# A fused attention and expert block on eight cores: one product of the query stage in plain fp32 with its fold moved, and cross attention with exponentials kept in PSUM

## The chip, the cores and the metric

The kernel runs on the 8 cores of one Trainium2 chip. Each core takes 16 of the 128 sequences, and no core talks to another. The metric is device time in microseconds (us) of the slowest core; smaller is better.

## The reference

Three residual sublayers work on x (128 sequences of 32 rows, 256 columns): latent cross attention, a slot attention, and a mixture of experts. The change touches the first alone. For each of 16 heads it computes, with `n` the layer-normalised rows and `c` a context of 257 rows by 64:

```python
q_hk = (n @ Wq.T).reshape(B, S, 16, 128)
q_big = rope(einsum('bshk,hkq->bshq', q_hk, w_kc_q))        # 192 columns a head
scores = einsum(q_big @ W_qr, rope(c) @ W_kr)               # 257 keys
attn = softmax(scores)
x = x + (attn @ rope(c) @ w_kc_kv) @ Wo.T
```

## The kernel before, in words

A core has 512 query rows (16 batches of 32). The kernel has four blocks, one after the other with a barrier between: `make_queries`, `attend`, `slot_attention` and `experts`. Each engine's order of work is written out by hand and held together by semaphores.

**The query stage** (`make_queries`) loops over heads. `over_heads` runs steps t from -3 to 15, and `at(o)` is head t+o. In one step PE makes `q_ps` of head t+3 (L69 to L71: three fp32r products for each of two column halves, from weights and rows split into a high and a low part), then `big_ps` of head t+2 (L69 to L71 again, two output halves of 96 rows, three products each, from the split `wkq` and the split `q`), and at odd t the queries of the head pair (L316, plain fp32, two heads side by side in the array). At t in `FOLD_AT`, which is (-3, -1), PE also folds `W_qr` with `W_kr` (L300), from the buffer `fold_w`. ACT copies `q_ps` to `q_high` (L195), copies `big_ps` to `crossed` (L200), copies the finished queries (L204), and rounds the next head's `wq` and `wkq` to their high parts (L217, head t+7). POOL first rotates the keys of half of the first context (L399 to L405), and then, in each step, multiplies `crossed` of head t+2 by the sines (L248) and makes the low parts of `wq` and `wkq` (L254, for heads 4 to 15, so in 12 steps). DVE adds the two rotated halves (L366, two instructions for head t+1), makes `q_low` of head t+3 (L372), multiplies `big_ps` of head t+2 by the cosines (L377), and splits the queries (L383). The `crossed` buffers are two, so ACT's copy for head h waits for the sum of head h-2 (`turned_ready`); `q_ps` and `big_ps` have two buffers each. The query weights come in four pieces over SP's queue: `wq` piece k waits until piece k-2 was split, and `wkq` piece k likewise (L158 to L161). Behind them SP issues `wkv` and the large `fold_w<-in_xwo_t`, which waits for all four folds.

**The cross attention** (`attend`) works in 32 units, two to a batch (four head pairs each). `over_units` runs steps t. In one step PE does, in this order: the transposes of a batch's keys (unit t+5, first unit of a batch only, L493), the scores of unit t+3 (L503, six fp32r products to one of two `score_ps` buffers), the transposes of the weights of unit t (L514), and for the second unit of a batch the context product (L529). DVE does the maxima of unit t+3 (L630), one of the two copies of the turned weights of unit t (L635), the reciprocals of unit t+2 (L644), its scaling (L647, two instructions of 257 columns on `weights` in SBUF), and the low part of the turned keys (L653). ACT does the other copy (L558) and the exponentials of unit t+3 (L570), which read `score_ps` and write `weights` in SBUF. PE's scores of unit u wait for the exponentials of unit u-2:

```python
                    until(pe, s["weighed"], u - 1)
```

POOL meanwhile rotates the second half of the keys and splits the weights of the next block (L592, L594).

Of the kernel before, what the change touches and what calls it, by code (L numbers as in the profile page):

```python
# [7 lines left out]
F32 = mybir.dt.float32  # L8
# [13 lines left out]
P = 128  # L22
# [51 lines left out]
def make_queries(nc, sem, w, x_sb, moments, rstd, stats, ident, minus_half, rotation, queries, keys, raw, turning, staging, fold_w, wkv, omap, e_sb):  # L74
# [6 lines left out]
    with ExitStack() as ctx:  # L81
# [9 lines left out]
        wq, wkq = halves("wq", [P, 2, DC, HG * HK]), halves("wkq", [P, 2, HG, CQ])  # L91
# [5 lines left out]
        def carve(parts, shape):  # L97
# [9 lines left out]
        q_high, q_low = ([sb(f"q_{half}{n}", [P, ROWS], F32R) for n in range(2)] for half in ("high", "low"))  # L107
# [12 lines left out]
                 "wq_high_ready", "wq_low_ready", "wkq_high_ready", "wkq_low_ready", "folded", "fold_copied",  # L120
                 "q_done", "q_high_ready", "q_low_ready", "big_done", "big_ready", "straight_ready", "crossed_ready",
# [7 lines left out]
        FOLD_AT = (-3, -1)  # L129
# [11 lines left out]
        def head_weights(h, half):  # L141
            k, j = divmod(h, HG)
            return wq[half][:, k % 2, :, j * HK:(j + 1) * HK], wkq[half][:, k % 2, j, :]

        def raw_weights(h):
            k, j = divmod(h, HG)
            return wq_raw[k % 2][:, :, j * HK:(j + 1) * HK], wkq_raw[k % 2][:, j, :]
# [5 lines left out]
        def _(sp):  # L153
# [3 lines left out]
            for k in range(PIECES):  # L157
                until(sp, s["wq_low_ready"], HG * (k - 1))  # L158
                sp.dma_start(wq_raw[k % 2], w["wq"][k]).then_inc(wq_loaded[k], 16)
                until(sp, s["wkq_low_ready"], HG * (k - 1))  # L160
                sp.dma_start(wkq_raw[k % 2], w["wkq"][k * HG:(k + 1) * HG].rearrange("h k q -> k h q")).then_inc(wkq_loaded[k], 16)  # L161
                if k == 0:
                    sp.dma_start(wqr[:, :, :], w["wqr_t"].rearrange("h r q -> r h q")).then_inc(s["g_loaded"], 16)
                    sp.dma_start(wkr[:, :, :], w["wkr_t"].rearrange("h r d -> r h d")).then_inc(s["g_loaded"], 16)
# [6 lines left out]
        def _(act):  # L171
# [15 lines left out]
            act.wait_ge(wkq_loaded[0], 16)  # L187
            act.activation(wkq[0][:, 0, :, :], wkq_raw[0], ACT.Copy).then_inc(s["wkq_high_ready"], HG)

            def step(t, at):  # L190
                if at(3) is not None:
# [3 lines left out]
                    act.activation(q_high[h % 2][:, :], q_ps[h % 2][:, :], ACT.Copy).then_inc(s["q_high_ready"], 1)  # L195
# [15 lines left out]
                if split_at(t):  # L211
                    h = split_at(t)
                    for loaded, done, to, source, ready in zip((wq_loaded, wkq_loaded), ("q_done", "big_done"), head_weights(h, 0), raw_weights(h),
                                                               ("wq_high_ready", "wkq_high_ready")):
                        act.wait_ge(loaded[h // HG], 16)
                        until(act, s[done], h - 2 * HG + 1)
                        act.activation(to, source, ACT.Copy).then_inc(s[ready], 1)  # L217
# [6 lines left out]
        def _(pool):  # L224
# [19 lines left out]
            def step(t, at):  # L244
# [5 lines left out]
                if split_at(t):  # L250
                    h = split_at(t)
                    for high, low, source, half_ready in zip(head_weights(h, 0), head_weights(h, 1), raw_weights(h), ("wq", "wkq")):
                        pool.wait_ge(s[f"{half_ready}_high_ready"], h + 1)
                        pool.tensor_tensor(low, source, high.bitcast(F32), ALU.subtract).then_inc(s[f"{half_ready}_low_ready"], 1)  # L254
# [6 lines left out]
        def _(pe):  # L261
# [8 lines left out]
            def step(t, at):  # L270
                if at(3) is not None:
# [3 lines left out]
                    until(pe, s["q_low_ready"], h - 1)  # L275
# [4 lines left out]
                if at(2) is not None:  # L280
                    h = at(2)
                    k, j = divmod(h, HG)
                    pe.wait_ge(s["wkq_low_ready"], h + 1)
                    pe.wait_ge(s["q_low_ready"], h + 1)
# [3 lines left out]
                    for c in range(2):  # L288
                        last = split_product(pe, big_ps[h % 2][0:QC, c, :], [half[:, k % 2, j, c * QC:(c + 1) * QC] for half in wkq],
                                             (q_high[h % 2][:, :], q_low[h % 2][:, :]), True, True)  # L290
# [28 lines left out]
                for n in quarters_at.get(t, ()):  # L319

                    pe.wait_ge(s["o_loaded"], 32)
                    pe.wait_ge(s["q_low_ready"], H)
# [10 lines left out]
        def _(dve):  # L333
# [18 lines left out]
            dve.wait_ge(rotation_loaded, 16 * len(rotation))  # L352
# [4 lines left out]
            dve.wait_ge(s["wkq_high_ready"], HG)  # L357
            dve.tensor_tensor(wkq[1][:, 0, :, :], wkq_raw[0], wkq[0][:, 0, :, :].bitcast(F32), ALU.subtract).then_inc(s["wkq_low_ready"], HG)

            def step(t, at):  # L360
# [7 lines left out]
                if at(3) is not None:  # L368
                    h = at(3)
                    dve.wait_ge(s["q_high_ready"], h + 1)  # L370
                    until(dve, s["big_done"], h - 1)
                    dve.tensor_tensor(q_low[h % 2][:, :], q_ps[h % 2][:, :], q_high[h % 2][:, :].bitcast(F32), ALU.subtract).then_inc(s["q_low_ready"], 1)  # L372
# [36 lines left out]
def attend(nc, sem, w, x_sb, queries, keys, rotation, raw, turning, omap, ident, mask, stats, moments, rstd, minus_half, rows_split, staging, split, e_sb):  # L409
# [8 lines left out]
    with ExitStack() as ctx:  # L418
# [62 lines left out]
        def _(pe):  # L481
            pe.wait_ge(s["padded"], 1)

            def step(t, at):
# [10 lines left out]
                if at(3):  # L495
                    b, j, u = at(3)
                    pe.wait_ge(s["keys_low_ready"], b + 1)
                    until(pe, s["weighed"], u - 1)
# [46 lines left out]
        def _(act):  # L545
            act.wait_ge(s["padded"], 1)

            def step(t, at):
# [14 lines left out]
                if at(3):  # L563
# [3 lines left out]
                    until(act, s["weights_turned"], u - NW + 1)  # L567
                    until(act, s["inverted"], u - NW + 1)
                    for e in range(2):
                        last = act.activation(weights[u % NW][:, e, 0:L], score_ps[u % 2][:, e, 0:L], ACT.Exp, bias=peak[:, u % NW, e:e + 1],  # L570
# [49 lines left out]
        def _(dve):  # L620
# [4 lines left out]
            def step(t, at):  # L625
# [15 lines left out]
                if at(2):  # L641
# [4 lines left out]
                    for e in range(2):  # L646
                        last = dve.tensor_scalar(weights[u % NW][:, e, 0:L], weights[u % NW][:, e, 0:L], inverse[:, u % NW, e:e + 1], None, ALU.mult)  # L647
                    last.then_inc(s["scaled"], 1)
# [933 lines left out]
```

## Time and profile before

| what | us |
|---|---|
| runs | 494.31, 495.27, 497.08 (median 495.27) |
| profiled execution, its own time | 495.61 |
| its span on core 3, the slowest | 493.7 |
| spans of the other cores | 479.5 to 492.7 |
| busy on core 3: PE, DVE, ACT, POOL | 417.2, 321.0, 223.6, 209.2 |

The span runs from the first to the last instruction of the core. The query stage fills it from its start to about 134.9 us, `attend` from there to about 248, and the other two blocks the rest. Busy shares are averages over blocks that have different limits; what a change in one block is worth has to be read in that block.

### The profile page before, as it was taken

Reading aid. Unit: us, or ns where it says so; the run is one execution under the profiler, and the core shown is the slowest. Engines: PE = TensorE matmul, PEld = TensorE weight load, DVE = VectorE, ACT = ScalarE, POOL = GpSimd, SP = SyncE. Lnnn points to the kernel's source line nnn. Section 1 sums busy time; section 2 is a strip of 40 time slices with the busy share of each in tenths; the row PEclk is TensorE's granted clock in tenths of the full one; section 3 lists DMA queues with packets and bytes.
Section 4 is the critical chain, followed back from the end, with each engine's and each line's share of the span. In section 5 each row is a group of like instructions: output and inputs, shape, how many; then the busy total and the mean of one; then the engine's idle time right before and its main releaser. Section 6 shows DMA issues by size and latency. Waiting matters only on the chain. (4 is left out here: it accounts for less than half of the span.)

```text
span 493.7 us, 8036 instructions; the slowest of 8 cores (479.5 to 493.7 us)
## 1 busy us (share of the span) xinstructions
PE 417.2 (84%) x2741; PEld 321.6 (65%) x2741; DVE 321.0 (65%) x654; ACT 223.6 (45%) x609; POOL 209.2 (42%) x198
## 2 busy tenths in 40 slices
PE   0359876996588699899889999999999997778996
PEld 0257543552265376656577899899999987566985
DVE  3405889687379958686336777777777778753432
ACT  1214533343166337474335545655554554425432
POOL 2257859489399800200015456455545444211000
PEclk9957989698759889999999999999999999999999
DMA  7940460000064000000040005002100200000001
GB/s 171 174 112 1 112 177 0 1 0 1 0 220 158 36 1 1 1 2 1 1 191 2 1 1 193 2 1 92 64 2 1 113 0 1 2 0 2 1 0 44
DMA packets 14075, 23.29 MB, mean 47 GB/s; under 512 B 5673, under 2 KB 12526, under 8 KB 13268
## 3 DMA queue, kind: packets, MB, share of 16 engines
q1 hardware_dynamic: 12516, 21.46, 14.5%
q0 software_dynamic: 832, 1.06, 1.1%
q8 instruction: 23, 0.38, 0.3%
q10 hardware_dynamic: 688, 0.26, 0.2%
q14 instruction: 16, 0.13, 0.1%
HBM read 22.24 MB, written 0.52 MB: 46 GB/s over the span
## 5 line engine op out<-in xcount | busy, mean ns | idle before, releaser
L829 POOL TENSOR_TENSOR group_low<-staging,group_high 128x512 fp32r<-128x512 f32 (+1 forms) x18 | 33.2, 1861 | 37.4 <-ACT group_high L1097 37.4
L248 POOL TENSOR_TENSOR q_crossed<-q_crossed,sin_q 96x1024 f32<-96x1024 f32 x16 | 39.8, 2488 | 17.8 <-ACT q_crossed L200 17.8
L366 DVE TENSOR_TENSOR q_straight<-q_straight,q_crossed 96x512 f32<-96x512 f32 x32 | 38.7, 1248 | 9.3 <-POOL q_crossed L248 9.0
L514 PE MATMUL a_weight_ps<-ident,a_weights 128*86 128x128 f32 x192 | 29.6, 294 | 7.6 <-DVE a_weights_t L635 7.6
L570 ACT ACTIVATE a_weights<-a_score_ps,a_peak 128x257 f32<-128x257 f32 x64 | 29.6, 470 | 12.0 <-DVE a_peak L630 11.9
L647 DVE TENSOR_SCALAR a_weights<-a_weights,a_inverse 128x257 f32<-128x257 f32 x64 | 32.3, 547 | 1.1
L514 PEld LDWEIGHTS a_weight_ps<-ident,a_weights 128*86 128x86 f32 x192 | 20.8, 130 | 13.9 <-issue 12.2
L69 PE MATMUL s_vg_ps<-group_low,rows_high 128*128 128x512 f32 x64 | 28.0, 438 | 1.9 <-ACT s_values L1063 1.8
L200 ACT ACTIVATE q_crossed<-q_big_ps 96x1024 f32<-96x1024 f32 x16 | 16.3, 1022 | 28.8 <-PE q_big_ps L71 28.8
L1028 ACT ACTIVATE s_prob<-s_ok 128x256 f32<-128x256 f32 x16 | 6.7, 417 | 47.1 <-DVE s_ok L1158 47.1
L1199 DVE RECIPROCAL s_inv_z<-s_s_ps 128x256 f32<-128x256 f32 x16 | 28.0, 1747 | 0.0
L630 DVE TENSOR_REDUCE a_peak<-a_score_ps 128x2 f32<-128x514 f32 x32 | 21.9, 685 | 7.1 <-PE a_score_ps L503 7.1
L529 PE MATMUL a_context_ps<-a_weights_t,keys 86*64 86x256 f32 x192 | 25.6, 403 | 0.7 <-ACT a_weights_t L558 0.7
L558 ACT ACTIVATE a_weights_t<-a_weight_ps 86x384 f32<-86x384 f32 x32 | 15.6, 487 | 22.7 <-PE a_weight_ps L514 22.7
L601 POOL TENSOR_TENSOR rstd<-moments,minus_half 128x1 f32<-128x1 f32 x3 | 1.7, 563 | 57.1 <-DVE moments L664 57.1
L71 PE MATMUL s_vg_ps<-group_high,rows_high 128*128 128x512 f32 x64 | 25.3, 395 | 0.0
L70 PE MATMUL s_vg_ps<-group_high,rows_low 128*128 128x512 f32 x64 | 25.1, 392 | 0.0
L316 PE MATMUL q_query_ps<-q_straight,q_gmap 96*64 96x512 f32 x64 | 20.0, 757 | 5.8 <-DVE q_straight L366 5.8
L69 PE MATMUL q_big_ps<-q_q_low,q_wkq_high 128*96 128x512 f32 x32 | 15.2, 475 | 10.9 <-issue 10.9
L807 POOL TENSOR_TENSOR s_root<-s_mean_sq,minus_half 128x4 f32<-128x4 f32 x16 | 16.2, 1012 | 18.2 <-DVE s_mean_sq L1175 18.2
L1313 PEld LDWEIGHTS e_y_ps<-staging,e_hidden 128*128 128x128 f32 x168 | 21.6, 191 | 3.4 <-ACT e_hidden L1355 1.7
L1191 DVE SCALAR_TENSOR_TENSOR s_heads<-s_head_ps,s_root,s_gate 128x128 f32<-128x128 f32 x64 | 18.0, 345 | 8.4 <-POOL s_root L807 8.4
(264 smaller groups left out, 1283.5 us busy)
## 6 DMA issues: line engine op xcount, KB each, us to landing
staging<-in_slot_w SPq DMA_DIRECT2D x4, 2304.0 KB, 10.9
staging<-in_wq SPq DMA_DIRECT2D x4, 512.0 KB, 13.2
fold_w<-in_xwo_t SPq DMA_DIRECT2D x1, 2048.0 KB, 14.5
staging<-in_ffn_a SPq DMA_DIRECT2D x1, 1856.0 KB, 9.5
staging<-in_wkq SPq DMA_DIRECT2D x4, 384.0 KB, 11.6
staging<-in_ffn_b SPq DMA_DIRECT2D x1, 1344.0 KB, 6.8
staging<-in_ctx POOLq DMA_DIRECT2D x2, 510.0 KB, 11.4
fold_w<-in_wqr_t SPq DMA_DIRECT2D x1, 768.0 KB, 12.8
```

The costliest lines, as they stand in the source:

```text
L69: pe.matmul(out, high, moving_low, start=start, stop=False, **options)
L70: pe.matmul(out, low, moving_high, start=False, stop=False, **options)
L71: return pe.matmul(out, high, moving_high, start=False, stop=stop, **options)
L248: pool.tensor_tensor(crossed[h % 2][:, :, :, :], crossed[h % 2][:, :, :, :], over_batches(rotation["sin_q"][:, :, :]), ALU.mult).then_inc( ...
L366: last = dve.tensor_tensor(straight[h % 4][:, c, :, :], straight[h % 4][:, c, :, :], crossed[h % 2][:, 1 - c, :, :], ALU.add)
L514: last = pe.transpose(weight_ps[0:LN, e, c * P:(c + 1) * P], weights[u % NW][:, e, c * LN:(c + 1) * LN], ident[:, :])
L529: last = pe.matmul(context_ps[e * CD:(e + 1) * CD, 0:NJ * P], keys[:, b, c, 0, :], weights_t[b % 2][:, e, c, :, :].rearrange("p j r -> p ( ...
L570: last = act.activation(weights[u % NW][:, e, 0:L], score_ps[u % 2][:, e, 0:L], ACT.Exp, bias=peak[:, u % NW, e:e + 1], accum_out=total[:, ...
L630: dve.tensor_reduce(peak[:, u % NW, :], score_ps[u % 2][:, :, 0:L], X, ALU.max, negate=True).then_inc(s["peak_ready"], 1)
L647: last = dve.tensor_scalar(weights[u % NW][:, e, 0:L], weights[u % NW][:, e, 0:L], inverse[:, u % NW, e:e + 1], None, ALU.mult)
L829: pool.tensor_tensor(low, part_of(staging[m % 2], part), high.bitcast(F32), ALU.subtract).then_inc(low_ready[part], 1)
L1199: dve.reciprocal(inv_z[u % 2][:, :], s_ps[:, 256:256 + GM]).then_inc(s["inv_z_ready"], 1)
```

## The change

In the query stage:
- `q_ps` is copied whole to `q_full` (fp32), and `big_ps` is one plain fp32 product per half, on `wkq_raw` as it was loaded. The high and low parts of `wkq` and of `q` are gone, with the instructions that made them on ACT, POOL and DVE.
- `FOLD_AT` is (-1, 0).
- SP's wait ahead of `wkq` piece k is for `big_done` of its buffer's last head.
- DVE's wait for the rotation tables stands behind the split of the turned rows.

In the cross attention:
- the exponentials are written back over the scores in `score_ps`;
- one `tensor_tensor` of 514 columns per unit multiplies them by the reciprocals into `weights`, in place of two `tensor_scalar`;
- PE's scores of unit u wait for the scaling of unit u-2;
- the wait for `weights_turned` moves from ACT to DVE.

```diff
-        wq, wkq = halves("wq", [P, 2, DC, HG * HK]), halves("wkq", [P, 2, HG, CQ])
+        wq = halves("wq", [P, 2, DC, HG * HK])
...
-        FOLD_AT = (-3, -1)
+        FOLD_AT = (-1, 0)
...
-                until(sp, s["wkq_low_ready"], HG * (k - 1))
+                until(sp, s["big_done"], HG * (k - 1))
...
-            act.wait_ge(wkq_loaded[0], 16)
-            act.activation(wkq[0][:, 0, :, :], wkq_raw[0], ACT.Copy).then_inc(s["wkq_high_ready"], HG)
...
-                    act.activation(q_high[h % 2][:, :], q_ps[h % 2][:, :], ACT.Copy).then_inc(s["q_high_ready"], 1)
+                    act.activation(q_full[h % 2][:, :], q_ps[h % 2][:, :], ACT.Copy).then_inc(s["q_ready"], 1)
...
-                    for high, low, source, half_ready in zip(head_weights(h, 0), head_weights(h, 1), raw_weights(h), ("wq", "wkq")):
-                        pool.wait_ge(s[f"{half_ready}_high_ready"], h + 1)
-                        pool.tensor_tensor(low, source, high.bitcast(F32), ALU.subtract).then_inc(s[f"{half_ready}_low_ready"], 1)
+                    pool.wait_ge(s["wq_high_ready"], h + 1)
+                    pool.tensor_tensor(head_weights(h, 1), raw_weights(h), head_weights(h, 0).bitcast(F32), ALU.subtract).then_inc(s["wq_low_ready"], 1)
...
-                    pe.wait_ge(s["wkq_low_ready"], h + 1)
-                    pe.wait_ge(s["q_low_ready"], h + 1)
+                    pe.wait_ge(wkq_loaded[k], 16)
+                    pe.wait_ge(s["q_ready"], h + 1)
...
                     for c in range(2):
-                        last = split_product(pe, big_ps[h % 2][0:QC, c, :], [half[:, k % 2, j, c * QC:(c + 1) * QC] for half in wkq],
-                                             (q_high[h % 2][:, :], q_low[h % 2][:, :]), True, True)
+                        last = pe.matmul(big_ps[h % 2][0:QC, c, :], wkq_raw[k % 2][:, j, c * QC:(c + 1) * QC], q_full[h % 2][:, :], start=True, stop=True)
...
-            dve.wait_ge(s["wkq_high_ready"], HG)
-            dve.tensor_tensor(wkq[1][:, 0, :, :], wkq_raw[0], wkq[0][:, 0, :, :].bitcast(F32), ALU.subtract).then_inc(s["wkq_low_ready"], HG)
+            dve.wait_ge(rotation_loaded, 16 * len(rotation))
...
-                if at(3) is not None:
-                    h = at(3)
-                    dve.wait_ge(s["q_high_ready"], h + 1)
-                    until(dve, s["big_done"], h - 1)
-                    dve.tensor_tensor(q_low[h % 2][:, :], q_ps[h % 2][:, :], q_high[h % 2][:, :].bitcast(F32), ALU.subtract).then_inc(s["q_low_ready"], 1)
...
-                    until(pe, s["weighed"], u - 1)
+                    until(pe, s["scaled"], u - 1)
...
-                    until(act, s["weights_turned"], u - NW + 1)
                     until(act, s["inverted"], u - NW + 1)
                     for e in range(2):
-                        last = act.activation(weights[u % NW][:, e, 0:L], score_ps[u % 2][:, e, 0:L], ACT.Exp, bias=peak[:, u % NW, e:e + 1],
+                        last = act.activation(score_ps[u % 2][:, e, 0:L], score_ps[u % 2][:, e, 0:L], ACT.Exp, bias=peak[:, u % NW, e:e + 1],
...
-                    for e in range(2):
-                        last = dve.tensor_scalar(weights[u % NW][:, e, 0:L], weights[u % NW][:, e, 0:L], inverse[:, u % NW, e:e + 1], None, ALU.mult)
-                    last.then_inc(s["scaled"], 1)
+                    until(dve, s["weights_turned"], u - NW + 1)
+                    dve.tensor_tensor(weights[u % NW][:, :, 0:L], score_ps[u % 2][:, :, 0:L], inverse[:, u % NW, :].unsqueeze(2).to_broadcast([P, 2, L]),
+                                      ALU.mult).then_inc(s["scaled"], 1)
```

## Rows read from the trace of the kernel before

**Rows 1.** The cores: span and mean granted TensorE clock of two of them.

```profile
core 3: 493.7 us, clock 0.938
...
core 6: 481.7 us, clock 0.954
```

**Rows 2.** Busy times by stretch on core 3 (stretch and length, PE to POOL, granted clock).

```profile
38.00:109.00 71.00, 62.05 (x243) 37.09 (x242) 55.70 (x58) 32.30 (x57) 52.06 (x39) 0.87 0.19 51
...
149.40:186.30 36.90, 29.60 (x214) 20.04 (x213) 30.81 (x60) 17.65 (x60) 21.23 (x19) 0.91 0.19 65
186.30:233.90 47.60, 44.18 (x348) 30.71 (x347) 35.65 (x101) 28.54 (x97) 3.82 (x14) 1.00 0.01 1
```

**Rows 3.** Groups of instructions in the query stage, core 3 (busy, mean ns).

```profile
L248 POOL TENSOR_TENSOR q_crossed<-q_crossed,sin_q 96x1024 f32<-96x1024 f32 x16 | 39.8, 2488 | 17.8 <-ACT q_crossed L200 17.8
...
L377 DVE TENSOR_TENSOR q_straight<-q_big_ps,cos_q 96x1024 f32<-96x1024 f32 x16 | 19.4, 1210 | 5.3 <-ACT q_crossed L200 5.3
L200 ACT ACTIVATE q_crossed<-q_big_ps 96x1024 f32<-96x1024 f32 x16 | 16.3, 1022 | 28.8 <-PE q_big_ps L71 28.8
...
L254 POOL TENSOR_TENSOR q_wkq_low<-staging,q_wkq_high 128x192 fp32r<-128x192 f32 x12 | 10.7, 891 | 0.0
```

**Rows 4.** The timeline of core 3, start of the query stage.

```profile
29.61 0.99 POOL L399 TENSOR_TENSOR staging<-staging,cos_k 86x384 f32<-86x384 f32 x1 [14.77 <-DMA staging<-in_ctx]
30.39 5.38 PE L300 MATMUL q_query_ps<-fold_w 64*96 64x64 f32 x32 [8.09 <-DMA fold_w<-in_wkr_t]
...
37.98 0.73 POOL L254 TENSOR_TENSOR q_wq_low<-staging,q_wq_high 128x256 fp32r<-128x256 f32 x1
...
41.85 2.38 POOL L248 TENSOR_TENSOR q_crossed<-q_crossed,sin_q 96x1024 f32<-96x1024 f32 x1 [2.59 <-ACT q_crossed L200]
```

**Rows 5.** The same timeline, middle and end of the stage: PE, DVE, POOL.

```profile
52.11 0.40 PE L69 MATMUL q_big_ps<-q_q_low,q_wkq_high 128*96 128x512 f32 x1
...
53.27 0.40 PE L71 MATMUL q_big_ps<-q_q_high,q_wkq_high 128*96 128x512 f32 x1
...
53.60 1.94 PE L316 MATMUL q_query_ps<-q_straight,q_gmap 96*64 96x512 f32 x8
...
58.93 4.51 DVE L366 TENSOR_TENSOR q_straight<-q_straight,q_crossed 96x512 f32<-96x512 f32 x2
...
65.28 1.29 DVE L366 TENSOR_TENSOR q_straight<-q_straight,q_crossed 96x512 f32<-96x512 f32 x2
...
108.86 2.40 POOL L248 TENSOR_TENSOR q_crossed<-q_crossed,sin_q 96x1024 f32<-96x1024 f32 x1 [1.18 <-ACT q_crossed L200]
```

**Rows 6.** The timeline of POOL on core 6, two heads of the query stage.

```profile
57.87 2.82 POOL L248 TENSOR_TENSOR q_crossed<-q_crossed,sin_q 96x1024 f32<-96x1024 f32 x1
...
62.35 2.86 POOL L248 TENSOR_TENSOR q_crossed<-q_crossed,sin_q 96x1024 f32<-96x1024 f32 x1
```

**Rows 7.** DMA issues of the query stage (KB each, median us to landing).

```profile
fold_w<-in_xwo_t SPq DMA_DIRECT2D x1, 2048.0 KB, 14.5
...
staging<-in_wkq SPq DMA_DIRECT2D x4, 384.0 KB, 11.6
```

**Rows 8.** The timeline of PE on core 3: a projection, then one batch.

```profile
178.73 3.72 PE L539 MATMUL a_turn_ps<-omap,a_context 128*128 128x256 f32 x16
...
188.09 0.39 PE L503 MATMUL a_score_ps<-a_keys_t,queries_low 64*128 64x258 f32 x2
...
188.64 0.85 PE L514 MATMUL a_weight_ps<-ident,a_weights 128*86 128x128 f32 x6
189.43 0.39 PE L503 MATMUL a_score_ps<-a_keys_t,queries_low 64*128 64x258 f32 x2
...
190.99 1.52 PE L529 MATMUL a_context_ps<-a_weights_t,keys 86*64 86x256 f32 x12
...
192.81 0.39 PE L503 MATMUL a_score_ps<-a_keys_t,queries_low 64*128 64x258 f32 x2
```

**Rows 9.** The same batch on DVE, and one scaling while POOL is busy (159.56).

```profile
159.56 3.68 DVE L647 TENSOR_SCALAR a_weights<-a_weights,a_inverse 128x257 f32<-128x257 f32 x2
...
188.75 0.69 DVE L630 TENSOR_REDUCE a_peak<-a_score_ps 128x2 f32<-128x514 f32 x1 [0.55 <-PE a_score_ps L503]
...
190.20 0.62 DVE L647 TENSOR_SCALAR a_weights<-a_weights,a_inverse 128x257 f32<-128x257 f32 x2
```

More of the change, by code:

```diff
@@ L106, in make_queries @@
         rows = carve(P, [2, D])
-        q_high, q_low = ([sb(f"q_{half}{n}", [P, ROWS], F32R) for n in range(2)] for half in ("high", "low"))
+        q_full = [sb(f"q_full{n}", [P, ROWS]) for n in range(2)]
         crossed = [sb(f"crossed{n}", [QC, 2, B, S]) for n in range(2)]
@@ L119, in make_queries @@
         names = ("g_loaded", "o_loaded", "omap_folded", "rows_ready", "rows_turned", "xt_high_ready", "xt_low_ready",
-                 "wq_high_ready", "wq_low_ready", "wkq_high_ready", "wkq_low_ready", "folded", "fold_copied",
-                 "q_done", "q_high_ready", "q_low_ready", "big_done", "big_ready", "straight_ready", "crossed_ready",
+                 "wq_high_ready", "wq_low_ready", "folded", "fold_copied",
+                 "q_done", "q_ready", "big_done", "big_ready", "straight_ready", "crossed_ready",
                  "turned_ready", "query_done", "query_high_ready", "query_low_ready", "direct_ready", "swapped", "keys_ready",
@@ L142, in head_weights @@
             k, j = divmod(h, HG)
-            return wq[half][:, k % 2, :, j * HK:(j + 1) * HK], wkq[half][:, k % 2, j, :]
+            return wq[half][:, k % 2, :, j * HK:(j + 1) * HK]
         def raw_weights(h):
             k, j = divmod(h, HG)
-            return wq_raw[k % 2][:, :, j * HK:(j + 1) * HK], wkq_raw[k % 2][:, j, :]
+            return wq_raw[k % 2][:, :, j * HK:(j + 1) * HK]
         def over_batches(table):
@@ L212, in step @@
                     h = split_at(t)
[L213 to L217, printed above, removed]
+                    act.wait_ge(wq_loaded[h // HG], 16)
+                    until(act, s["q_done"], h - 2 * HG + 1)
+                    act.activation(head_weights(h, 0), raw_weights(h), ACT.Copy).then_inc(s["wq_high_ready"], 1)
                 for n in quarters_at.get(t, ()):
@@ L274, in step @@
                     pe.wait_ge(s["wq_low_ready"], h + 1)
-                    until(pe, s["q_low_ready"], h - 1)
+                    until(pe, s["q_ready"], h - 1)
                     for c in range(DC):
@@ L321, in step @@
                     pe.wait_ge(s["o_loaded"], 32)
-                    pe.wait_ge(s["q_low_ready"], H)
+                    pe.wait_ge(s["q_ready"], H)
                     pe.wait_ge(s["big_ready"], H - 1)
@@ L351, in _ @@
             dve.tensor_tensor(wq[1][:, 0, :, :], wq_raw[0], wq[0][:, 0, :, :].bitcast(F32), ALU.subtract).then_inc(s["wq_low_ready"], HG)
-            dve.wait_ge(rotation_loaded, 16 * len(rotation))
             for i in range(NT):
```

## The prediction

> **What bounds the kernel now.** I read the cores first, then busy times by stretch, then the timeline of the two stages that the diff touches. Core 3 sets the time and core 6 is 12 us shorter [rows 1]; the reader is to see that identical programs drift apart, and will see below where. All sums are for core 3, whose span is 493.7 in a profiled execution of 495.61, 0.34 above the median of the runs.
>
> In the query stage no engine is full [rows 2]: the chain is a loop of several. POOL holds 2.49 us per head for the sine product [rows 3] and starts one every (108.86 - 41.85)/13 = 5.15 us on core 3 [rows 4, 5], but every 4.48 us on core 6 [rows 6]. Here the two cores part. DVE's two sums (L366) take 1.29 us alone and 4.51 us beside POOL [rows 5], and POOL's product grows from about 2.38 to 2.82 when a sum gets in front of it [rows 4, 6]: the two exclude one another, each half of a sum holding POOL for about 0.45 us. On core 3 the second half sometimes loses its turn and waits for a whole sine product; then `q_low`, queued behind it on DVE, is late, and PE idles.
>
> In the cross attention the late batches (windows cut where the contexts of batches 5 and 13 start) have PE busy 44.2 of 47.6 us at full clock [rows 2]: PE is the bound. A batch takes 192.81 - 188.09 = 4.72 us, and the scores of its two units start 1.34 us apart [rows 8]. The early batches are slower: a scaling of 0.62 us took 3.68 while POOL split weights [rows 9].
>
> **Query stage, start.** PE waited 8.09 us for the folds' weights at t = -3 [rows 4]. With the folds at -1 and 0, heads 0 and 1 go ahead of them, so both `crossed` copies can lie ready when POOL ends its keys at 37.98. POOL then does one low part (0.73) and starts the first sine product at 38.7 instead of 41.85: 3.1 us gained. The gain is capped by POOL, whose keys waited for the context's DMA until 29.61 [rows 4]. The third `wkq` piece no longer loads in that stretch, which may bring the context sooner: 0 to 2 us, taken as 0. The folds' own PE time is moved beside that POOL chain and costs nothing; without that cover it is the 5.4 us of the first row of PE.
>
> **Query stage, PE.** `big` was six products, 53.27 - 52.11 + 0.23 = 1.39 us. Plain fp32 is priced by L316: four such products of 512 columns in 1.94 us, two at a time side by side [rows 5], so 0.9 to 0.97 for one round. The new halves have 96 output rows each and can't share the array's columns: 2 x 0.9 = 1.8 us, 0.4 more per head. Beside q (1.39) and half of L316 (0.95) that makes PE 4.1 us per head, under the loop below, so the increase costs nothing unless the clock falls.
>
> **Query stage, the loop.** POOL loses `wkq_low` (0.89 x 12) [rows 3], DVE its `q_low`, ACT a small copy. But `crossed` still has two buffers, and only one small POOL instruction is left between sine products to let DVE's halves in. I walk one head: sine product 2.35, first half 0.45, `wq_low` 0.70, second half 0.45, ACT's copy into the freed buffer 1.02 [rows 3], hand-overs about 0.15: 5.1 us. Meanwhile DVE's cosine product (1.21) [rows 3] ends 0.1 us after POOL has taken the port again, so the next halves wait for a whole sine product: the pattern holds itself. I take 5.0, as some heads will win that race. From 38.7: 7 us for the first two heads (their copies are ready), 9 x 5.0, and 2 x 4.7 without low parts: head 13 at 100.1, against 108.86. That is 8.8 us; I take 8. Bounds: POOL's own work (2.35 + 0.70 + 0.9 = 4.0, PE 4.1) gives 16 us; a loop as long as before with the old start gives 0. The rest of the stage, POOL's last keys and the last heads, stays.
>
> SP's queue: the third `wkq` piece now waits for head 3's product (about 48 us) and the fourth for head 7's (about 68). Each lands in about 12 us [rows 7], and is needed at about 74 and 93. Behind the fourth stands the 2 MB load, landing near 87 [rows 7] and needed near 98. All are covered, the last by 11 us.
>
> **Cross attention.** The scores of unit u now wait for the scaling of u-2. Let s be the start of scores in the first unit of a batch. DVE's maximum starts at s + 0.66, PE's transposes end at s + 1.40 [rows 8, 9], the copy and the reciprocal follow, and the scaling starts at s + 2.11 (190.20 - 188.09). Its new form was never run here; its nearest rows are the 514-column maximum from PSUM, 0.69, and the cosine product, 1.21 for 1,024 columns. I take 0.69; bounds 0.62 (as now) and 1.2. With some 0.1 for the hand-over the second unit's scores start at s + 2.92, where they start at s + 1.34 now. From there PE has its own work until the next batch: scores and transposes 1.34 as in the first unit, then context and keys 192.81 - 190.99 = 1.82 [rows 8], together 3.16, longer than DVE's 2.92: nothing is added. A batch takes 6.08 in place of 4.72, **1.36 more**. DVE, which looks faster with one instruction for two, moves nothing: its turn-around is now inside PE's loop.
>
> Eight batches from 186.3 to 233.9: 8 x 1.36 = +10.9. The five before them, with one projection inside, took 36.9 [rows 2]. The projection is PE's 3.72 [rows 8] and about 1.1 of waits around it, 4.8; new 5 x 6.08 + 4.8 = 35.2: -1.7, since a scaling that reads PSUM and one small operand no longer fights POOL, as the cosine product never did (1,210 ns mean beside it) [rows 3]. First units, at the low clock (twice the PE times): +1.8, an estimate by the same walk, 0.9 for each of the first two batches. Batches 14 and 15 have no scores behind them. Sum +11; bounds +6 (clock and starts kind) and +18 (scaling at 1.2 us: 0.5 more on each of 15 first units).
>
> The Trainium skill (SBUF — State Buffer, Who interferes with whom) says that a DVE instruction with at most one SBUF input outside the two-port modes does not contend with GpSimd, and that otherwise issue order decides who waits. By that rule the new scaling never waits for POOL; the 1,210 ns of L377 agree. If it did contend, the early term would be 0 instead of -1.7.
>
> **Sum.** -8 + 11 = +3 on the span: 498.6 by the profiled execution, 498.3 by the median, which I take. The cores that now run 4.48 us per head lose in the query stage and draw level with core 3, so the slowest of eight doesn't get luck back.
>
> **Rivals.**
> - *The port falls open.* If DVE's halves win their turn, as on core 6, a sine product can start every 4.1 us and the query stage gains 16, not 8: 490, faster. It decides itself where DVE's cosine product ends against POOL's next start. For it: that race is 0.1 us wide, and a late PE would hold POOL back and let DVE in. Against: after one won race the walk falls back into the slow pattern. 0.2.
> - *The clock.* PE now waits 1.6 us in each batch and about 2 us in each pair of heads. The stretch from 38 to 109 was granted 0.87 on average, so some of it ran at 1.2 GHz [rows 2]. If the low level takes a third of the new stage, PE needs 8.2 us per head there, 3.2 more than the loop, on 4 heads: 13 us go, about 510 with the first batches. Against: the stretch from 149.4 was granted 0.91 with PE busy 80% [rows 2]. 0.15.
> - *The scores' wait is hidden.* If scaling ended ahead of the scores' turn, cross attention would lose nothing and gain 1.7: 485.6. The walk misses by 1.6 us, so 0.07.
> - *The sum as above*: 494 to 503. 0.58.
>
> **Numbers.** A measurement of this kernel can tell about 0.5% (2.5 us) from no change. Slower by more: about half of the main case, the clock case, and a little: 0.47. Faster: both gaining cases 0.25. Within: 0.28. The range from 488 to 507 takes in the first rival and most of the second. The main case alone is 494 to 503.
>
> **What would show it.** Right: scores of a batch start 2.9 and 3.1 us apart instead of 1.34 and 3.38; DVE's scaling 0.69 with no stretch by POOL; the first sine product at 38.7; sine products 5.0 apart; PE's `big` 1.8 us. Wrong: scores 1.3 apart (the wait hidden), a scaling near 1 us, sine products under 4.5 or over 5.5 apart, a granted clock under 0.8 in the query stage, or a PE waiting for `wkq` pieces.

## The result, and the profile after

| kernel | median of its runs, us | ratio to before |
|---|---|---|
| before | 494.88 (494.31 to 497.08, 4 runs) | |
| changed | 537.12 (534.80 to 563.54, 4 runs) | 1.079, 95% interval 1.073 to 1.086 |

The forecast was 498.3 us, from 488 to 507. The changed kernel is 42.2 us slower. The profiled execution took 534.80 us, 2.3 below the median. In the runs below some executions are disturbed on a few cores, and the ratios leave them out; where a kernel has no ratio, that is why.

First the cores: all eight are slow (526.8 to 533.0 us), with a mean granted clock of 0.875 to 0.897, where before it was 0.938 to 0.968 on the eight, two of which stand in [rows 1].

```profile
core 3: 533.0 us, clock 0.875
...
core 6: 528.8 us, clock 0.890
```

Then busy times by stretch on core 3 (stretch and length, PE, PEld, DVE, ACT, POOL, granted clock, DMA).

```profile
38.00:109.00 71.00, 64.66 (x236) 33.98 (x234) 60.53 (x47) 30.00 (x46) 51.16 (x32) 0.93 0.18 56
140.00:190.00 50.00, 41.21 (x198) 26.02 (x196) 23.11 (x48) 18.74 (x64) 23.43 (x21) 0.50 0.14 53
...
190.00:194.00 4.00, 4.00 (x11) 2.99 (x10) 0.00 (x0) 0.39 (x1) 0.00 (x0) 0.50 0.00 0
194.00:198.00 4.00, 3.44 (x19) 2.48 (x18) 1.19 (x4) 0.39 (x1) 0.11 (x1) 0.83 0.00 0
198.00:202.00 4.00, 2.46 (x24) 1.84 (x24) 3.24 (x7) 1.60 (x6) 0.46 (x1) 1.00 0.00 0
202.00:206.00 4.00, 4.00 (x23) 2.36 (x20) 1.40 (x4) 1.97 (x7) 0.00 (x0) 0.52 0.00 0
...
210.00:214.00 4.00, 4.00 (x27) 2.36 (x25) 1.70 (x4) 2.15 (x7) 0.00 (x0) 0.70 0.00 0
...
220.00:260.00 40.00, 32.76 (x186) 21.87 (x184) 21.30 (x47) 15.46 (x53) 2.95 (x13) 0.70 0.00 1
```

The first row is the query stage: the granted clock went up, from 0.87 [rows 2] to 0.93. The second is cross attention: 50 us with a granted clock of 0.50, which is 1.2 GHz throughout. Before, the stretch from 149.4 was at 0.91 and the one after it at 1.00 [rows 2]. PE is not overfull in it, with 41.2 busy of 50. Nor is it over at 190 us: the stretch from 220 to 260 was granted 0.70. The loss is here, not in the query stage.

The timeline of PE on the same core shows a batch at 1.2 GHz, the rise and fall of the clock around a projection, and a batch at full clock.

```profile
168.03 2.83 PE L515 MATMUL a_context_ps<-a_weights_t,keys 86*64 86x256 f32 x12
...
175.40 0.58 PE L489 MATMUL a_score_ps<-a_keys_t,queries_low 64*128 64x258 f32 x2 [1.54 <-DVE a_weights L632]
...
177.78 2.83 PE L515 MATMUL a_context_ps<-a_weights_t,keys 86*64 86x256 f32 x12
...
190.30 6.19 PE L525 MATMUL a_turn_ps<-omap,a_context 128*128 128x256 f32 x16
...
200.34 0.39 PE L489 MATMUL a_score_ps<-a_keys_t,queries_low 64*128 64x258 f32 x2 [1.53 <-DVE a_weights L632]
...
213.50 0.39 PE L489 MATMUL a_score_ps<-a_keys_t,queries_low 64*128 64x258 f32 x2
...
216.46 0.39 PE L489 MATMUL a_score_ps<-a_keys_t,queries_low 64*128 64x258 f32 x2 [1.54 <-DVE a_weights L632]
...
219.61 0.39 PE L489 MATMUL a_score_ps<-a_keys_t,queries_low 64*128 64x258 f32 x2
...
222.56 0.55 PE L489 MATMUL a_score_ps<-a_keys_t,queries_low 64*128 64x258 f32 x2 [1.54 <-DVE a_weights L632]
```

At full clock the walk holds: scores 216.46 - 213.50 = 2.96 us apart, then 3.15, a batch of 6.11 where the prediction had 2.92, 3.16 and 6.08. At 1.2 GHz a batch takes 177.78 - 168.03 = 9.75 us. The reader is to see the 1.54 us of idle in front of the second unit's scores at both levels, put down to DVE's scaling (L632): it is the wait that the change made. The clock rises during the projection, 16 products with nothing between them (0.50, then 0.83, then 1.00), and is down again from 202, one pause later. It comes up once more at about 212, inside a context product and with no projection near, holds for a batch and a half, and falls behind the pause that ends at 222.56. So a projection is not what it takes, and one such pause does not always bring it down: it stayed up over the one that ends at 216.46.

The scaling costs what it was taken for, and GpSimd never stretches it. In the groups of DVE in cross attention the 32 stand with one mean; the shortest took 693 ns and the longest 695:

```profile
L632 DVE TENSOR_TENSOR a_weights<-a_score_ps,a_inverse 128x514 f32<-128x514 f32 x32 | 22.2, 693 | 1.1
```

And in the query stage, in the groups of instructions from 38 to 109 us (`big` is four records per head, at full clock 1.88 us for the four), then on the timeline one `big`, and POOL's sine products of head 0 and head 13:

```profile
L283 PE MATMUL q_big_ps<-q_q_full,staging 128*96 128x512 f32 x56 | 27.1, 607 | 1.5 <-DVE q_straight L363 1.5
```

```profile
39.39 2.34 POOL L243 TENSOR_TENSOR q_crossed<-q_crossed,sin_q 96x1024 f32<-96x1024 f32 x1
...
50.73 1.88 PE L283 MATMUL q_big_ps<-q_q_full,staging 128*96 128x512 f32 x4
...
101.86 2.38 POOL L243 TENSOR_TENSOR q_crossed<-q_crossed,sin_q 96x1024 f32<-96x1024 f32 x1 [1.74 <-ACT q_crossed L197]
```

Head 0's starts at 39.39 (38.7 forecast, 41.85 before), head 13's at 101.86 (100.1 forecast, 108.86 before) [rows 4, 5].

### The profile page after: what moved, and what is told of

It reads as the page before. It is cut to its first block and busy times, and to the rows that moved or that the text cites. A ratio compares the mean times of both kernels' runs of the same rounds, so it can differ in the third digit from the quotient of the medians.

```text
span 533.0 us, 7902 instructions; the slowest of 8 cores (526.8 to 533.0 us)
## 1 busy us (share of the span) xinstructions
PE 446.9 (84%) x2709; PEld 333.0 (62%) x2709; DVE 314.9 (59%) x605; ACT 220.7 (41%) x596; POOL 200.4 (38%) x186
## 5 line engine op out<-in xcount | busy, mean ns | idle before, releaser
L357 DVE TENSOR_TENSOR q_straight<-q_straight,q_crossed 96x512 f32<-96x512 f32 x32 | 50.2, 1607 | 12.7 <-POOL q_crossed L243 12.2
L283 PE MATMUL q_big_ps<-q_q_full,staging 128*96 128x512 f32 x64 | 32.7, 635 | 9.0 <-ACT q_q_full L192 7.5
L500 PE MATMUL a_weight_ps<-ident,a_weights 128*86 128x128 f32 x192 | 39.1, 360 | 0.7 <-DVE a_weights_t L620 0.7
L489 PE MATMUL a_score_ps<-a_keys_t,queries_low 64*128 64x258 f32 x64 | 16.3, 497 | 25.8 <-DVE a_weights L632 25.8
L515 PE MATMUL a_context_ps<-a_weights_t,keys 86*64 86x256 f32 x192 | 35.8, 529 | 0.7 <-ACT a_weights_t L544 0.7
L363 DVE TENSOR_TENSOR q_straight<-q_big_ps,cos_q 96x1024 f32<-96x1024 f32 x16 | 19.4, 1211 | 19.0 <-ACT q_crossed L197 19.0
L489 PEld LDWEIGHTS a_score_ps<-a_keys_t,queries_low 64*128 64x128 f32 x64 | 8.6, 249 | 33.5 <-issue 33.0
L555 ACT ACTIVATE a_score_ps<-a_score_ps,a_peak 128x257 f32<-128x257 f32 x64 | 28.1, 439 | 1.8 <-DVE a_peak L615 1.7
L309 PE MATMUL q_query_ps<-q_straight,q_gmap 96*64 96x512 f32 x64 | 17.4, 669 | 12.6 <-DVE q_straight L357 12.6
L620 DVE COPY a_weights_t<-a_weight_ps 86x384 f32<-86x384 f32 x32 | 17.7, 553 | 16.6 <-PE a_weight_ps L500 15.6
L515 PEld LDWEIGHTS a_context_ps<-a_weights_t,keys 86*64 86x64 f32 x192 | 16.8, 185 | 14.0 <-issue 11.0
```

The source lines that it names most:

```text
L283: last = pe.matmul(big_ps[h % 2][0:QC, c, :], wkq_raw[k % 2][:, j, c * QC:(c + 1) * QC], q_full[h % 2][:, :], start=True, stop=True)
L357: last = dve.tensor_tensor(straight[h % 4][:, c, :, :], straight[h % 4][:, c, :, :], crossed[h % 2][:, 1 - c, :, :], ALU.add)
L489: last = pe.matmul(score_ps[u % 2][:, e, 0:LC * LN], mine, keys_t[b % 2][e * CD:(e + 1) * CD, of_keys, :], start=term == 0, stop=term == 2 ...
L500: last = pe.transpose(weight_ps[0:LN, e, c * P:(c + 1) * P], weights[u % NW][:, e, c * LN:(c + 1) * LN], ident[:, :])
L515: last = pe.matmul(context_ps[e * CD:(e + 1) * CD, 0:NJ * P], keys[:, b, c, 0, :], weights_t[b % 2][:, e, c, :, :].rearrange("p j r -> p ( ...
L555: last = act.activation(score_ps[u % 2][:, e, 0:L], score_ps[u % 2][:, e, 0:L], ACT.Exp, bias=peak[:, u % NW, e:e + 1], accum_out=total[:, ...
```

## The experiments

The theory behind them, called C in the expectations: the scores' new wait for the scaling makes TensorE pause in every batch, and with those pauses its clock is held at 1.2 GHz, so that the whole cross attention runs slow, not just the pauses. The rivals are Q (the fp32 products of the query stage leave the clock low), W (the exponentials into PSUM and the new scaling are dear in themselves) and P (TensorE has too much to do). "Before" was run beside each group of kernels; its median was 494.88 us for the first eight and 496.63 for the last four.

### The query stage alone

The changed `make_queries` with `attend` as before.

> The query stage as changed, the cross attention as before. Theory C (the loss is all in the cross attention: the scores' wait for the scaling leaves PE pauses, and in them the granted clock falls and stays low): the cross attention takes 113 us as before, the query stage ends about 6 us earlier, so 488 to 490 us. Rival Q (the plain fp32 products of the query stage leave PE at its low clock, and the cross attention inherits it): the first cross-attention batches run at 1.2 GHz for tens of us here too, and the time is 500 us or more.

Measured: 492.57 us, ratio 0.998 (0.994 to 1.002), spans of 486.8 to 490.8 us in the profiled execution. That is over the 488 to 490 expected, and far under Q's 500. On core 3 the busy times of the stretch from 140 to 190, at a granted clock of 0.84 (the one from 190 to 220 is at 1.00):

```profile
140.00:190.00 50.00, 44.17 (x308) 30.01 (x309) 41.64 (x87) 26.79 (x90) 23.58 (x21) 0.84 0.14 52
```

Q is out. The query stage gives little: core 3 gained 6.3 us (493.7 to 487.4) while core 1 went from 480.9 to 490.8, its sine products from 4.36 to 5.00 us apart.

### The cross attention alone

The changed `attend` behind the query stage of before.

> The cross attention as changed, the query stage as before. Theory C: the batches take 9.75 us while the clock is at its low level and 6.1 us at the high one, the low level lasts from the start for 50 us or more, and the time is 535 to 545 us. Rival Q: the clock rises within 15 us of the start of the cross attention as in the kernel before, and the time is 505 to 512 us.

Measured: 536.94 us, ratio 1.088 (1.076 to 1.100). The whole loss sits in this half. In the profiled execution one core of the eight kept a clock of 0.940 and took 510.8 us; the others took 522.8 to 534.2.

### The wait alone

```diff
-                    until(pe, s["weighed"], u - 1)
+                    until(pe, s["scaled"], u - 1)
```

This is the kernel before with that one line. Exponentials still go to SBUF and the scaling still is two instructions.

> The kernel before with one line changed: the scores of unit u wait for the scaling of unit u-2 in place of its exponentials; exponentials and scalings stay in SBUF and in two instructions. Theory C (the wait alone makes the pauses): 535 to 550 us, somewhat over e2, as the scalings still contend with POOL. Rival W (writing exponentials to PSUM or the 514-column scaling costs the time): under 505 us.

Measured: 536.13 us, ratio 1.088 (1.076 to 1.100), as much as the whole change. The timeline of PE on core 5:

```profile
153.58 0.58 PE L503 MATMUL a_score_ps<-a_keys_t,queries_low 64*128 64x258 f32 x2 [3.92 <-DVE a_weights L647]
...
163.25 0.58 PE L503 MATMUL a_score_ps<-a_keys_t,queries_low 64*128 64x258 f32 x2 [1.46 <-DVE a_weights L647]
165.64 2.83 PE L529 MATMUL a_context_ps<-a_weights_t,keys 86*64 86x256 f32 x12
...
175.32 2.24 PE L529 MATMUL a_context_ps<-a_weights_t,keys 86*64 86x256 f32 x12
```

The same pause (1.46 us) and the same slow batch (9.68 us). W is out as the cause of the loss: one changed wait, with no new instruction, is enough. The equal total is put together in another way, though. While POOL is busy the old scaling is stretched and the pause is 3.92 us; in return the low clock lasts less long on this core (0.63 from 140 to 190).

### Work in the pause

The changed kernel, with three products of 128 columns on the identity in the pause, into columns of PSUM that nothing reads:

```diff
+                if at(0) and at(0)[1] == 1:
+                    b, j, u = at(0)
+                    until(pe, s["context_ready"], b)
+                    for k in range(3):
+                        pe.matmul(context_ps[:, 256:384], ident[:, :], ident[:, :], start=True, stop=True)
```

> The changed kernel with three extra 128-column products of the identity with itself, put into unused columns of the context's bank, in the pause of every first unit of a batch; nothing reads them. Theory C (pauses hold the clock down): the clock rises soon after the start of the cross attention and stays at 2.4 GHz, batches take 6.1 us, and the time falls from 537 to about 500 to 506 us although PE does more. Rival P (the clock is low because PE does too much, or for a reason outside PE's pauses): 537 us or more.

Measured: 505.16 us, ratio 1.023 (1.012 to 1.034). TensorE does more and the kernel is 32.0 us shorter, so P is out. Busy times by stretch, then PE's timeline, both of core 3:

```profile
140.00:190.00 50.00, 42.87 (x330) 32.31 (x330) 32.52 (x70) 24.85 (x85) 24.24 (x23) 0.92 0.16 55
```

```profile
197.27 0.39 PE L489 MATMUL a_score_ps<-a_keys_t,queries_low 64*128 64x258 f32 x2
...
198.51 0.83 PE L506 MATMUL a_context_ps<-ident 128*128 128x128 f32 x6
200.21 0.39 PE L489 MATMUL a_score_ps<-a_keys_t,queries_low 64*128 64x258 f32 x2 [0.87 <-DVE a_weights L637]
```

The scores are still 2.94 us apart: nothing of the wait is gone, only its idle part is 0.87 instead of 1.54 us. What changed is the clock, 1.00 from 150 us to the end of the cross attention on all eight cores. So the 42.2 us come apart, by medians that each stand beside a kernel before of 494.88: the query stage 492.57 - 494.88 = -2.3, the longer batches 505.16 - 492.57 = +12.6, and the clock 537.12 - 505.16 = +32.0. The last two are steps from kernel to kernel and not quite pure: from 140 to 190 us the clock of this one is 0.92, and 0.84 with the query stage alone. The products fill the pause and add work at once, so this run doesn't tell which of the two lifts the clock.

### The scaling ahead of the copy

In the changed kernel DVE copies the turned weights and then scales, though PE's next scores wait for the scaling and nothing hurries for the copy. The edit moves reciprocal and scaling up:

```diff
+                if at(2):
...
+                    dve.tensor_tensor(weights[u % NW][:, :, 0:L], score_ps[u % 2][:, :, 0:L], ...
                 if at(0):
                     b, j, u = at(0)
                     dve.wait_ge(s["weights_turned"], u + 1)
```

> The changed kernel with VectorE's work of a place in another order: the scaling comes ahead of the copy of the turned weights. Theory C (TensorE pauses in every batch for the scaling, and at that activity its clock stays at 1.2 GHz): the pause in front of the scores of a first unit falls by about the copy's length; by a walk over the measured lengths a batch takes 5.5 to 5.7 us at full clock instead of 6.1. The pauses stay, of about 1 us instead of 1.5, so two outcomes are open: where the clock still stays low, 525 to 532 us; where the shorter pause lets it rise, 498 to 503 us. Rival W (the scaling and the exponentials are dear in themselves): nothing changes, 534 to 540 us.

Measured: 506.98 us (497.74, 506.37, 507.60 and 533.50), between the two ranges expected: both outcomes came, on different cores of one run. The cores:

```profile
core 3: 491.3 us, clock 0.955
core 4: 505.7 us, clock 0.922
```

The other six took 489.0 to 492.0 us. Busy times by stretch of core 3, then PE's timeline of it:

```profile
140.00:190.00 50.00, 42.93 (x326) 29.90 (x326) 35.29 (x79) 28.30 (x97) 24.09 (x23) 0.92 0.16 54
```

```profile
206.88 0.39 PE L489 MATMUL a_score_ps<-a_keys_t,queries_low 64*128 64x258 f32 x2
...
209.18 0.39 PE L489 MATMUL a_score_ps<-a_keys_t,queries_low 64*128 64x258 f32 x2 [0.89 <-DVE a_weights L622]
...
212.34 0.39 PE L489 MATMUL a_score_ps<-a_keys_t,queries_low 64*128 64x258 f32 x2
```

A batch takes 5.46 us and the pause is 0.89. And core 4, busy times and timeline:

```profile
140.00:190.00 50.00, 47.58 (x234) 31.13 (x232) 25.72 (x56) 20.07 (x68) 24.84 (x24) 0.57 0.19 62
```

```profile
161.57 0.58 PE L489 MATMUL a_score_ps<-a_keys_t,queries_low 64*128 64x258 f32 x2 [0.24 <-DVE a_weights L622]
...
163.95 2.83 PE L515 MATMUL a_context_ps<-a_weights_t,keys 86*64 86x256 f32 x12
...
172.41 2.83 PE L515 MATMUL a_context_ps<-a_weights_t,keys 86*64 86x256 f32 x12
```

At 1.2 GHz the pause is down to 0.24 us and TensorE busy 47.6 of 50, and it still stays at 1.2 GHz until 183 us, where it comes up just ahead of a projection (all 16 products of it run at full clock, 3.72 us). The order of two DVE instructions was worth some 40 us on seven cores of this run (531 to 491), and not to be relied on.

### Scaling first and work in the pause

Both edits on the changed kernel.

> The changed kernel with the scaling ahead of the copy and with three more products of 128 columns in each batch's pause of TensorE (into columns of PSUM that nothing reads). It asks what is left of the loss when the clock is out of the way on every core. Theory C: at full clock a batch takes 5.5 to 5.7 us, eight late batches cost 6 to 8 us against before, the early ones gain some 2 to 5; the granted clock stays at 1.00 from about 150 us on all cores, and the time is 496 to 501 us, with less scatter than the 498 to 534 us of the same order without the products. If the products only help by chance, it scatters as that one does.

Measured: 494.56 us (493.64 to 495.33, 10 runs), ratio 0.998 (0.995 to 1.000). The scatter is gone: the spans of the profiled execution lie between 489.2 and 492.4, those of all ten between 488.4 and 493.5, and a batch keeps 5.46 us. It came out 1.4 us under the expected range. With the clock out of the way and the scaling first, the change costs nothing against before: what the eight late batches take, 8 x (5.46 - 4.72) = 5.9 us, must be given back by the query stage (2.3 us) and the early batches, which no run measures by themselves.

### The wait alone, with work in the pause

> The kernel before with the scores' wait for the scaling alone, and the three products in the pause. With the wait alone it took 536 us. Theory C: about 30 of those 41 us are the clock and come back, the wait itself stays: 500 to 507 us, late batches 5.7 to 6.1 us, clock 1.00 from about 150 us. If the wait itself is the whole price, it stays at 530 to 540 us.

Measured: 518.47 us (the lowest 511.42), ratio 1.039 (1.030 to 1.049) after 1.088 without the products: by the ratios a little over half of the loss comes back, not three quarters. Late batches take 6.03 us, as expected. But the clock did not reach 1.00 from 150 us: in the profiled execution the eight cores had 0.75 to 0.87 from 140 to 190, and 1.00 only behind that. What I had left out is seen on core 3, first on PE and then on DVE:

```profile
158.90 0.58 PE L503 MATMUL a_score_ps<-a_keys_t,queries_low 64*128 64x258 f32 x2 [3.73 <-DVE a_weights L652]
```

```profile
155.20 3.56 DVE L652 TENSOR_SCALAR a_weights<-a_weights,a_inverse 128x257 f32<-128x257 f32 x2
```

The old scaling of weights in SBUF, stretched beside GpSimd as before [rows 9], now stands in PE's loop, the three products don't cover 3.7 us of idle, and behind it the two score products take 0.58 us, as at 1.2 GHz. The new scaling (0.69 always) is what spares the changed kernel this. By the ratios that is (1.039 - 1.023) x 495 = 8 us against the changed kernel with the same products, of which the query stage has 2.3. That leaves an estimate of some 6 us for the new form of the scaling once PE waits for it, its effect on the clock included; the intervals of the two ratios allow 7 us more or less.

### The two halves of the query stage

The fold's place alone, on the kernel before (`FOLD_AT = (-1, 0)`), and the plain fp32 products alone (the changed query stage with `FOLD_AT = (-3, -1)`, cross attention as before).

> The kernel before with one edit: the turned product is folded one place later and in the same place as its head's last step. It separates the two halves of the change of the query stage. If the fold's place matters, the sine products start closer together or further apart than the 5.15 us per head of before, and the time leaves 494.9 us by 2 to 4 us; my walk has ScalarE and VectorE covering it, so 493 to 497 us.

> The kernel with the changed query stage and the cross attention of before, but with the fold where it was before: the plain fp32 products alone. If the fp32 products carry the query stage's gain by freeing the engines of the split, 491 to 494 us as with both; if the later fold is what lets them start, 495 to 500 us, with the sine products further apart than 4.8 us per head.

Measured: the fold alone 499.53 us, ratio 1.014 (1.006 to 1.022), over its range; the products alone 497.48 us, ratio 1.006 (1.002 to 1.010), in the range expected if the later fold lets them start. Each alone loses a little, and only together they come out level (0.998). With the fold alone, POOL and PE on core 3:

```profile
51.13 2.35 POOL L248 TENSOR_TENSOR q_crossed<-q_crossed,sin_q 96x1024 f32<-96x1024 f32 x1 [3.97 <-ACT q_crossed L200]
...
60.66 2.40 POOL L248 TENSOR_TENSOR q_crossed<-q_crossed,sin_q 96x1024 f32<-96x1024 f32 x1 [3.06 <-ACT q_crossed L200]
```

```profile
47.41 0.45 PE L69 MATMUL q_big_ps<-q_q_low,q_wkq_high 128*96 128x512 f32 x1 [3.77 <-POOL q_wkq_low L254]
...
49.93 5.38 PE L300 MATMUL q_query_ps<-fold_w 64*96 64x64 f32 x32
```

PE waits 3.77 us for the split of `wkq` and then has a fold of 5.38 us ahead of the next head: one interval of 9.5 us in place of about 5. The plain product removes the split that it waited for. Core 3 makes up for it all the same (head 13 at 104.27, before 108.86); the slowest core of this run, core 6 with 497.8 us, starts head 13 at 114.04, before 97.00, with intervals of up to 10.1 us. Why the two halves do better together is thus made likely by the removed split, and not shown by a run of its own.

### A third buffer for the crossed rows

The changed query stage, cross attention as before, and:

```diff
-        crossed = [sb(f"crossed{n}", [QC, 2, B, S]) for n in range(2)]
+        crossed = [sb(f"crossed{n}", [QC, 2, B, S]) for n in range(3)]
...
-                    until(act, s["turned_ready"], h - 1)
-                    act.activation(crossed[h % 2]...
+                    until(act, s["turned_ready"], h - 2)
+                    act.activation(crossed[h % 3]...
```

> The kernel with the changed query stage and the cross attention of before, with three buffers for the crossed rows instead of two, so that ScalarE need not wait for the sine addition of the head just behind. If the loop of ScalarE's copy, the sine product and the addition over two buffers sets the interval of 4.8 to 5.3 us per head, the interval falls to 4.2 to 4.5 us and the time to 485 to 489 us. If another engine sets it, the interval and the time stay as they were, 491 to 494 us.

Measured: 488.79 us (12 runs), ratio 0.993 (0.989 to 0.996), 3.8 us under the query stage alone. On core 3 the sine products of head 0 and head 13:

```profile
37.36 2.34 POOL L243 TENSOR_TENSOR q_crossed<-q_crossed,sin_q 96x1024 f32<-96x1024 f32 x1
...
96.61 2.36 POOL L243 TENSOR_TENSOR q_crossed<-q_crossed,sin_q 96x1024 f32<-96x1024 f32 x1 [0.45 <-ACT q_crossed L197]
```

The interval is (96.61 - 37.36) / 13 = 4.56 us, just over the expected 4.2 to 4.5. On the eight cores it is 4.37 to 4.71, and 4.80 to 5.02 with two buffers. The loop over two buffers did set the pace.

### A hybrid, without and with work in the pause

On the kernel of the last experiment, units 2 to 11 take the change's cross attention with the scaling first, all others that of before:

```diff
+        IN_PSUM = range(2, 12)
...
-                    until(pe, s["weighed"], u - 1)
+                    until(pe, s["scaled"] if u - 2 in IN_PSUM else s["weighed"], u - 1)
...
-                    until(act, s["weights_turned"], u - NW + 1)
+                    to = score_ps[u % 2] if u in IN_PSUM else weights[u % NW]
+                    if u not in IN_PSUM:
+                        until(act, s["weights_turned"], u - NW + 1)
```

> The kernel with the changed query stage and three crossed buffers (488.8 us), in which units 2 to 11, those beside which GpSimd is busy, take the form of the change (exponentials in PSUM, one scaling, ahead of the copy) and all others the form of before. The contexts of batches 0 to 5 took 37.5 us from first to last there, and 32.3 us in the changed kernel with the scaling first. If that gain stands without the late batches' price: 484 to 487 us. If the pauses of the ten units bring the clock down: 488 to 495 us.

> The same, with the three products in the pause of each of the first five batches. If the clock is what limits the one without them, 483 to 486 us and a granted clock of 1.00 from 150 us on all cores; if not, the same as without them.

Measured: 496.80 us without the products (spans from 478.2 to 495.3 in the profiled execution), a little over the 488 to 495 expected where the clock falls, and **482.59 us** with them (481.98 to 485.19, profiled spans from 476.4 to 480.1), ratio 0.973 (0.969 to 0.978). It is the fastest kernel of the study, 14.0 us under the kernel before beside it, and some of its products serve nothing but the clock. The pair is also a close look at the clock: with the products all eight cores are at 1.00 from 140 to 190 us, without them at 0.59 to 0.99. Without the products, busy times and PE of core 3:

```profile
140.00:190.00 50.00, 48.27 (x244) 31.12 (x243) 24.40 (x57) 20.09 (x69) 20.78 (x19) 0.59 0.13 48
```

```profile
139.08 0.58 PE L490 MATMUL a_score_ps<-a_keys_t,queries_low 64*128 64x258 f32 x2 [0.24 <-DVE a_weights L626]
...
140.02 1.51 PE L501 MATMUL a_weight_ps<-ident,a_weights 128*86 128x128 f32 x6
```

With them:

```profile
140.00:190.00 50.00, 47.81 (x383) 34.47 (x382) 35.53 (x89) 29.82 (x102) 19.74 (x17) 1.00 0.15 48
```

```profile
137.38 1.49 PE L507 MATMUL a_context_ps<-ident 128*128 128x128 f32 x6
...
139.54 0.86 PE L501 MATMUL a_weight_ps<-ident,a_weights 128*86 128x128 f32 x6
```

The six transposes of L501 are the same work in both; they take 1.51 us at 140.02 in the one and 0.86 at 139.54 in the other. From 130 to 138 us both kernels were granted 0.50, and the work of the two is the same but for the three products. At 1.2 GHz these are longer than the pause: they run from 137.38 until the scores at 138.80, where the other kernel has 0.24 us of idle, and put these scores off by 1.0 us. So here too they add work to PE as well as fill its idle time.

## Why the prediction was wrong

- **The step that failed** is the sum of cross attention, "With some 0.1 for the hand-over the second unit's scores start at s + 2.92 ... together 3.16 ... A batch takes 6.08 in place of 4.72", and then "Sum +11; bounds +6 (clock and starts kind) and +18". Its walk held (2.96, 3.15, 6.11, and +12.6 us with the clock up). But it priced the pause at its own length, and the full clock at which it was walked was taken from a kernel in which PE had no such pauses. With the pause the clock stayed low and a batch took 9.75 us. The upper bound had no room for that: it let the first units run at 1.2 GHz and no others, and its signs of being wrong looked for a low clock in the query stage alone. That term is +32.0 us, larger than everything else. That the new wait brings it is shown by making the wait alone, and that it is the clock by the products in the pause.
- **The clock rival** named the right mechanism and put it in the wrong place, at 13 us. It feared the query stage, where the clock rose to 0.93, and took the stretch from 149.4 with PE busy 80% at 0.91 [rows 2] as evidence that busy share protects. The changed kernel had 82% at 0.50: the busy share of a stretch did not tell the level. (At 1.2 GHz the same products keep PE busy longer, a context product 2.83 us instead of 1.51, so the 82% hold less work.) The Trainium skill (TensorE: Matmul & The Clock Gate, A second HAM failure mode: psum-queue depth-cycling) says of another kernel that short idles of the engine between groups of products came often enough to make its clock swing between the levels. This trace agrees in that idles of 1.54 us, one in each batch, go with a low clock that comes up and falls again (0.50, 0.83, 1.00 and 0.52 from 190 to 206 us); here it also stayed low for 50 us on end.
- **The query stage** is the second step that missed: it was forecast 8 us shorter. Core 3's sine product of head 13 came 7.0 us earlier, with the start 0.7 us later than forecast, and `big` 1.88 us for 1.8. But the query stage alone gave the kernel 2.3. The prediction said itself that the fast cores would draw level with core 3, and still carried core 3's whole gain into the sum for the slowest of eight. On this term it should have compared the slowest core of before with the level that all would reach: 493.7 against 490.8.
- **GpSimd's port** in cross attention came as forecast: 32 scalings at 693 ns, none stretched. "The port falls open" did not happen: sine products (101.86 - 39.39) / 13 = 4.81 us apart, against 5.0 forecast and 4.1 for that rival, and 4.8 to 5.1 on all eight cores.
- **The scores' wait is hidden** was refuted by the 1.54 us of idle.

What stays open: at 1.2 GHz, cores with the same idle of 0.24 us per batch parted. In the hybrid without the products core 0 had 0.99 from 140 to 190 us and core 3 had 0.59. No run here shows what decides that, nor whether the idle time holds the clock down or how little work stands beside it: the three products changed both.

## What to carry to other kernels

A new wait on TensorE can cost far more than its idle time where it comes back in every turn of a loop: price the loop at both levels of the clock, and let the range reach to the slow one. If a short pause can't be avoided, put the instruction that ends it first on its engine, and try work of no use in the pause; a granted clock that stays at the low level over many turns of a loop is the sign to look for, however busy the engine looks. Of a gain on the slowest core, count only what is left down to the core that becomes the slowest.

## What the runs showed of the hardware that I had not expected

- Pauses of 1.54 us, one per batch, went with 50 us at 1.2 GHz on end. The new wait cost as much with the new instructions as without (536.94 and 536.13 us).
- The clock came up in the projection, 16 products without idle, and was down again after the next batch's pause (0.50, 0.83, 1.00, 0.52 in four stretches of 4 us). It also came up without one, at 212 us in the changed kernel and at 183 us on core 4 with the scaling first.
- Once low, TensorE slowed down fills its own pause: idle fell from 0.89 to 0.24 us per batch with the scaling first, the engine was 47.6 of 50 us busy, and the clock still stayed down on core 4 until 183 us.
- Adding 0.83 us of products (at full clock) to each batch shortened the kernel by 32.0 us; in the first five batches of the hybrid they gave 14.2 us.
